# A decoder layer with routed experts: the run-time bounds test of the expert number is taken out of TensorE's program

### Which function is being tuned?

```python
gates = sigmoid(xf @ Wg)                      # 4096 tokens, 8 experts
vals, idx = top_k(gates, 2)
vals = vals / vals.sum(axis=-1, keepdims=True)
w = zeros((T, E)).at[arange(T)[:, None], idx].add(vals)
shared = silu(xf @ Ws1) * (xf @ Ws3) @ Ws2
h = silu(einsum('td,edf->tef', xf, We1)) * einsum('td,edf->tef', xf, We3)
routed = einsum('tef,efd,te->td', h, We2, w)
out = (shared + routed) / 3
```

### What does the change do?

The load of the expert number into a register of TensorE stays. The call that loads it no longer carries bounds; the bounds 0 to 8 are given to the compiler in a second call that skips the test at run time and states why the number lies within them.

```diff
 SPLIT = (18, 14)
+PE_ENGINE = mybir.EngineType.PE
...
                 if b == 0:
                     pe.wait_ge(halves[half]["gates"], SORTED)
-                return pe.value_load(halves[half]["expert"][0:1, b:b + 1], min_val=0, max_val=E)
+                number = nc.values_load(halves[half]["expert"][0:1, b:b + 1], engines=(PE_ENGINE,))
+                return nc.s_assert_within(number, 0, E, skip_runtime_bounds_check_because="the number counts the experts, of E, whose blocks end at or before this one")
```

### What did one profiled run look like?

How to read it: one execution, slowest core, us unless ns; L and a number is a source line. 1 busy time by engine, 2 the same in 40 slices (tenths; PEclk the granted TensorE clock), 3 DMA queues, 4 the chain that set the end, 5 groups by cost and what they waited for, 6 DMA issues and landing times.

```text
span 683.0 us, 25734 instructions
## 1 busy us (share of the span) xinstructions
PE 640.5 (94%) x10344; PEld 545.9 (80%) x10344; DVE 539.1 (79%) x1386; ACT 418.0 (61%) x1002; POOL 314.9 (46%) x320
## 2 busy tenths in 40 slices
PE   6999999999799999999999999998989999999990
PEld 3777777778699999999999988997867787777870
DVE  7899999974688878787888899877567555787796
ACT  3677776652666666666666656666565555555664
POOL 4457666534433334332222123777403741775572
PEclk9999999997999999999999999999999999999996
DMA  8322121000400000000000000111421335333124
GB/s 260 91 64 65 47 64 53 3 3 5 131 11 25 26 25 26 19 9 11 10 11 10 11 11 10 37 36 33 128 71 48 113 100 157 84 85 91 50 55 142
DMA packets 52067, 38.11 MB, mean 56 GB/s; under 512 B 3952, under 2 KB 48496, under 8 KB 51952
## 3 DMA queue, kind: packets, MB, share of 16 engines
q1 hardware_dynamic: 47856, 28.07, 14.1%
q0 software_dynamic: 4096, 8.40, 4.2%
HBM read 19.94 MB, written 16.52 MB: 53 GB/s over the span
## 4 chain that ended last, share of the span: by engine, by line
PE 81%; DVE 13%; ACT 3%; issue 2%; ACTq 0%; POOL 0%; DVEq 0%; POOLq 0%
PE banks L1203 5%; PE banks L1052 5%; PE banks L1025 5%; PE banks L170 5%; PE banks L1026 4%; PE banks L1027 4%; PE banks L226 4%; PE banks L1062 4%; PE banks L147 3%; PE banks L1204 3%; PE banks L1184 3%; PE banks L1182 3%; PE banks L1183 3%; PE banks L1193 3%; DVE ca_top L1299 3%; PE banks L1073 3%
## 5 line engine op out<-in xcount | busy, mean ns | idle before, releaser
L1729 POOL TENSOR_TENSOR ca_prob<-ca_prob,ca_rsum 128x1024 f32<-128x1024 f32 x32 | 60.9, 1904 | 161.9 <-DVE ca_rsum L1311 161.8
L322 POOL TENSOR_TENSOR sa_prob<-sa_logit,sa_top 128x512 f32<-128x512 f32 x64 | 65.4, 1044 | 57.1 <-DVE sa_top L270 54.1
L578 POOL DMA_INDIRECT x_sorted<-act,rt_pos x64 | 62.1, 971 | 53.0 <-DVE rt_pos L563 34.9
L1753 POOL DMA_INDIRECT ff_back<-y_sorted,rt_pos x64 | 61.1, 955 | 50.5 <-DMA y_sorted<-ff_rows 31.6
L1025 PE MATMUL banks<-ca_t_hi,ca_wqk 128*128 128x256 f32 x256 | 77.8, 304 | 3.5 <-issue 2.0
L1026 PE MATMUL banks<-ca_t_hi,ca_wqk 128*128 128x256 f32 x256 | 73.3, 286 | 0.0
L1027 PE MATMUL banks<-ca_t_lo,ca_wqk 128*128 128x256 f32 x256 | 73.3, 286 | 0.0
L1657 ACT ACTIVATE ff_ht<-banks 128x256 f32<-128x256 f32 x110 | 42.3, 385 | 50.4 <-PE banks L1193 50.1
L1588 ACT ACTIVATE ca_o<-banks 128x512 fp32r<-128x512 f32 x64 | 34.8, 596 | 49.8 <-PE banks L1073 49.8
L1203 PEld LDWEIGHTS banks<-w,ff_ht 128*128 128x128 f32 x220 | 33.2, 188 | 39.8 <-issue 29.8
L1415 DVE TENSOR_TENSOR ff_hidden<-ff_gated,banks 128x256 f32<-128x256 f32 x110 | 45.8, 416 | 22.5 <-ACT ff_gated L1651 20.8
(11 more groups left out here) (224 smaller groups left out, 1958.3 us busy)
## 6 DMA issues: line engine op xcount, KB each, us to landing
x_sorted<-zeros SPq DMA_DIRECT2D x9, 512.0 KB, 3.0
ff_rows<-x_sorted SPq DMA_DIRECT2D x8, 512.0 KB, 6.9
y_sorted<-ff_rows SPq DMA_DIRECT2D x8, 512.0 KB, 3.5
ca_cn<-in_ctx SPq DMA_DIRECT2D x16, 128.0 KB, 2.2
ca_w_raw<-in_L_ffn_We SPq DMA_DIRECT2D x16, 128.0 KB, 2.2
w<-in_L_ffn_We SPq DMA_DIRECT2D x2, 512.0 KB, 5.2
x_sorted<-act,rt_pos POOLq DMA_INDIRECT x64, 2.2
ff_back<-y_sorted,rt_pos POOLq DMA_INDIRECT x64, 2.6
```

The lines of the kernel that those rows point to most:

```text
L322: nc.gpsimd.tensor_tensor(heads(prob[:, i % 2, part]), heads(logit[:, i % 2, part]), over_keys(top[:, i % 2, hs]), ALU.subtract).then_inc( ...
L578: nc.gpsimd.indirect_dma_start(h["x"], bass.IndirectOffsetOnAxis(h["pos"][:, k, at:at + 1], 0), act[:, t, :], None).then_inc(h["sent"], 16)
L1729: nc.gpsimd.tensor_tensor(heads(prob[:, p, :]), heads(prob[:, p, :]), over_keys(rsum[:, p, :]), ALU.mult).then_inc(s["norm"], 1)
L1753: nc.gpsimd.indirect_dma_start(back[half][:, kth, t, :], None, h["y"], bass.IndirectOffsetOnAxis(h["pos"][:, kth, t:t + 1], 0)).then_inc(h ...
```

### How fast was the old version?

| what | value |
|---|---|
| median of 3 runs | 684.26 us (683.87 to 686.55) |
| profiled execution, its own time | 684.76 us |
| span in its trace | 683.0 us |
| PE busy | 640.5 us (94%), 10344 matmuls |
| PEld busy | 545.9 us (80%) |
| DVE, ACT, POOL busy | 539.1, 418.0, 314.9 us |
| chain that ended last | PE 81%, DVE 13%, ACT 3%, issue 2% |
| mean granted TensorE clock | 0.98 of full speed |

### What was expected?

The prediction took TensorE's sequencer to bound the expert phase: 12 us gained in routed blocks less 3 us of waiting at the half border gives 9 us, so 675.0 us, 8 times in 10 between 669.5 and 680.5 us.

### What happened to the run time?

The kernel needs nearly the same time, 0.42% less.

| | before | after |
|---|---|---|
| median | 684.79 us (683.40 to 686.62, 20 runs) | 681.82 us (680.50 to 686.35, 20 runs) |
| ratio, 95% interval | | 0.9958 (0.9947 to 0.9968) |
| span in the trace | 683.0 us | 681.2 us |
| instructions | 25734 | 25578 |
| first to last load of an expert number | 132.6 us | 129.9 us |

The change makes the kernel 0.42% faster, about 2.9 us. The forecast was 675.0 us with a range from 669.5 to 680.5 us: the direction was right, the size was three times too large, and the time lies outside the range.

A forecast was written before the change was run, and what follows sets the result against it.

The forecast's parts named there:

- What bounds the stretch: Expert phase, 78 routed blocks: TensorE's own sequencer sets the pace, loading the number and testing before issuing down's weight loads.
- What the change removes: Each routed block: register operations of 0.151 us and an assert of 0.018 us go, 0.169 us, perhaps 0.25 us with gaps.
- The room for it: Routed stretch: 77 steps of 1.72 us, 0.26 us over the shared pace, 20 us in all; 12 us counted as gain.
- A test costs what it lasts: Routed blocks: removed operations counted at their duration, 78 x 0.169 = 13.2 us, or 19.5 us with gaps, before limits.
- What becomes the next limit: Border between halves: half two's sorted rows bind, TensorE arrives some 7 us early and waits an estimated 3 us.
- The strongest way to no gain: Half border takes back the first half's gain and the register load alone keeps down as late, leaving 683 us.

### Why was the prediction wrong?

The kernel became 2.9 us faster (684.79 to 681.82 us, ratio 0.9958, interval 0.9947 to 0.9968); 9 us were forecast. **The main cause: in a block with a quick register load (about 0.30 us) the test ran for the most part while TensorE's array was still busy with matmuls issued earlier, so that the array paused by only 0.11 us in the median of the blocks where the sequencer was last, though a test held the sequencer for 0.285 us; and without the test the down product met VectorE's copy, which was ready little sooner.** In the last 67 routed blocks the array's pauses ahead of the down product and inside it came to 14.1 us before and 11.5 us after. In the blocks where the sequencer was last they fell from 8.5 to 2.8 us; in those where VectorE's copy of the down product of the block ahead was last they rose from 5.5 to 8.7 us.

The tests held the sequencer for 22 us in all, and 2.9 us came out as time. With a second PSUM bank for the down products, so that the wait for VectorE's copy is one block looser, the same change gave 6.7 us (682.24 to 675.54 us): that wait held back some 3 to 4 us. Some 15 us came out in neither pair of kernels. About 5 us of them (19 x 0.285 us, an estimate) belong to the first 19 routed blocks, whose pauses stayed at 8.3 us in both pairs and where the second bank was not yet in use. That the rest ran beside matmuls is read from the trace of the kernel without the test and with the second bank: 51 of its last 59 routed blocks have no pause over 0.05 us, so the test's going could give no more there.

Point by point:

- **What bounds the stretch** (the sequencer, which loads, tests and only then issues the down product): right as to who was last, wrong as to how much hung on it. In 48 of the last 67 routed blocks of before the sequencer was last, but in the 40 of them with a quick load the array paused for 4.5 us in all. In the other 8, whose register load took over 0.58 us instead of 0.30 us, it paused for 4.1 us. After the change the sequencer is last in 8 blocks only: with 76 of the 78 loads gone as well, and the address operations with them, the kernel still took 676.3 us, 5.5 us less, though the loads alone last 23 us.
- **What the change removes** (0.169 us of operations, perhaps 0.25 us with gaps): right in kind, and a little low; 0.285 us by the blocks with a slow load.
- **The room for it** (routed blocks 1.72 us apart, shared ones 1.46 us, so 20 us to be had, of which 12 us were counted): this is the step that failed. The term of 12 us measured 2.9 us. Idle time of the weight-load queue (0.28 and 0.70 us ahead of the down product) was read as time of the array. But 0.18 to 0.19 us of that idle time stays in a block whose array never pauses; the block with 0.28 us lost about 0.1 us, and the one with 0.70 us, whose load was slow, about 0.5 us. The 20 us match the array's pauses (19.1 us in 78 blocks), but these were not all the sequencer's: 8.3 us stand in the first 19 blocks, where no removal of a test changed them, and of the 14.1 us in the last 67 blocks (eight blocks are in both counts) 5.6 us were waits for VectorE and ScalarE. The pace of 1.46 us was that of the quickest shared blocks; the mean step of the shared blocks behind the routed ones is 1.60 us. And no term stood for the wait that the down product would meet next in the block itself.
- **A test costs what it lasts**: wrong, and a clear sign of the cause. A second test behind the first, shorter than it, made the kernel 8.0 us slower (693.4 us, ratio to before 1.0125, interval 1.0106 to 1.0143). With the first test alone the weights of the down product came only about 0.1 us too late for the array in a block with a quick load, so there was little to gain by taking it away and more to lose by adding to it.
- **What becomes the next limit** (the sorted rows of the second half, 3 us of waiting at the border between the halves): it did not happen; the term measured nothing. TensorE read the first number of the second half at 569.6 us instead of 570.0 us, 1.4 us sooner counted from the first load, so it was not 7 us early and met no such wait. The limit that did come next was in most blocks: the one PSUM bank of the down products, which VectorE must have copied out. After the change VectorE's copy is last in 57 of the last 67 routed blocks, against 15 before.
- **The strongest way to no gain** (the border takes the first half's gain, and the register load alone keeps down as late): its time, 683 us, was nearer to the result than the forecast, but that was luck: the border took nothing, and in most blocks it was VectorE's copy that kept down late, not the load.

That the copy is so late has a reason that the trace shows but no run tested: VectorE takes it behind the product of the hidden rows (0.42 us, then 0.28 us for the copy), which itself waits for ScalarE, so the copy moves with the array's own last up product and not with the sequencer.

### What carries over to other kernels?

Register work of the sequencer cost time here only as far as it outlasted the matmuls already issued. To see how far that is, compare the starts of the matmuls on either side, the second product behind the late weight load included, and not the idle time of the weight-load queue: that has a floor of its own (0.18 us here), to be read from a block that is known to run without a pause. Ask next which semaphore the freed sequencer will meet, and how long before its arrival that was set; here it was often 0.05 to 0.25 us, less than the 0.285 us taken away. A doubled cost is a cheap probe, but its slope is not the gain of removal: here adding a shorter test cost 8.0 us and removing the first gave 2.9 us.

### What did the runs show of the hardware?

A load of a number from SBUF into a register of TensorE's sequencer took 0.302 us in the median of each of the five kernels here that load the number for every block, but 0.58 to 1.07 us in 8 or 9 of the last 67 routed blocks. The slow ones come at much the same blocks in all five, often eight blocks apart; what makes them slow was not tried. In 7 of the 9 slow blocks of the kernel after the change the weight load followed the end of the load by 0.26 us, where with the test it took 0.54 to 0.59 us in 8 of 9. The mean step that ends at a slow block fell by less, from 2.028 to 1.879 us.

A weight load that reached TensorE up to about 0.14 us behind the start of the matmul ahead cost the array no more than 0.02 us in the traces before and after the change; at 0.24 us behind it, the array lost 0.11 us, and not at the next matmul but one product further on.
